# Row maxima from one pass of 64-row matmul pairs and one two-bank reduction, in a self-attention block

## The chip, the cores and the metric

The kernel runs on one NeuronCore of a Trainium2 chip. The metric is the device time of one execution in microseconds, lower is better. The core's engines each run their own program in order and meet through semaphores: TensorE (PE in the rows, its weight loads PEld), VectorE (DVE), ScalarE (ACT), GpSimd (POOL) and SyncE (SP), which here only issues DMAs.

## The reference

The input is 16 images of 512 channels and 32 x 32 pixels, so 1024 tokens. Each goes through a self-attention block with a residual and then through a channel gate, all in float32:

```
qkv  = xt @ W_qkv + b_qkv                 # (1024, 8 heads, 3 * 64)
attn = softmax(q @ k.T * 64 ** -0.5)      # (8, 1024, 1024)
x1   = (attn @ v) @ W_out + b_out + xt
y    = relu6(w_guide @ mean(x1));  y = relu6(bn(w_fuse @ y))
out  = x1 + y[:, :, None, None]
```

The softmax subtracts a maximum per query. Any number near the true row maximum serves, since it cancels in the quotient.

## The kernel before, in words

Float32 accuracy is kept by splitting each operand into a high half (rounded to fp32r) and a low half, and adding three matmuls per product. Every large matmul streams 512 columns.

One image ("batch") after the other is worked on. A batch has eight heads, and a head has 16 units `u` of work: two query halves of 512 columns by eight key tiles of 128. A unit is five matmuls on TensorE: two for the scores of step `g` (`scores`) and three for the attention times values of step `g - 3` (`values`). ScalarE takes the exponential twice (`p_hi`, `p_raw`), VectorE or in units 4, 7, 10, 13 GpSimd subtracts them (`p_low`). Beside these five matmuls `beside(h, u)` hangs other work on fixed units. Every engine walks through the same list in its own program, so the tables set the order on all of them:

- `QK_AT`: in units 0 and 3 the projection of the next head's q and k, half by half: 12 matmuls into the bank `ps_p`, two ScalarE copies (the high halves), two VectorE subtractions (the low halves), and `twice` on SyncE, a DMA that copies the high half of k from partitions 64 to 127 into partitions 0 to 63 of `k_twice`.
- `OUT_AT`: in units 7, 9, 11 and 14 of heads 2 to 6 the output projection of an earlier pair of heads, three matmuls into `ps_p` and a VectorE addition (`out_add`).
- `max`: the row maxima that the next head's softmax subtracts. Sixteen matmuls per head, one per unit, each of 128 queries against 512 keys, into the two banks of `ps_m` in turn. `q_both` holds q high in partitions 0 to 63 and q low in 64 to 127, `k_twice` has k high in both, so one matmul with 128 rows gives (q high + q low) k high. VectorE reduces each bank to a column of `top_half`, and after eight of them a small reduction to `top`. A matmul waits for the reduction two before it.
- `SHIFT1_AT`, `SHIFT0_AT`: a transpose of four columns of `top` (4 x 128, through `ps_p`), which ScalarE negates and a DMA puts into row 64 of `q_shift`, from where the second score matmul adds it.
- `DEN_AT`, `RCP_AT`, `NORM_AT`: the softmax denominators of a finished query half: ScalarE `den` (units 11 and 3), a DMA that spreads the row over partitions, a VectorE reciprocal (units 13 and 5), a DMA to DRAM and one back into `res`, and the VectorE multiplication `normalise` (units 0 and 8). The second half is finished in the head after its own, at units 3, 5 and 8.

Between two batches stands the `SEAM`: the values projection of the next batch (eight `v` of 12 matmuls each), its first head's q and k, the last steps of the old batch and the first 13 maxima of the new one. A register loop runs from head 2 to head 2. In heads 0 and 1 of a batch the tail of the batch before it (last output projections, gate, final addition) lies in the same units.

VectorE's order inside a unit is: `p_low(u - 1)`, then `out_add`, then the maximum, then reciprocal and `normalise`.

Of the kernel before, what the change touches and what calls it, by code (L numbers as in the profile page):

```python
# [10 lines left out]
AX_X = mybir.AxisListType.X  # L11
# [46 lines left out]


def beside(h, u):  # L60
# [7 lines left out]
    if u < MAX_LATE:  # L68
        items.append(("max", h, u + UNITS - MAX_FROM))
    if u >= MAX_FROM and h + 1 < HEADS:  # L70
        items.append(("max", h + 1, u - MAX_FROM))
# [30 lines left out]
def attention_block_kernel(nc, x, w_qkv, b_qkv, w_out, b_out, w_guide, w_fuse, gamma, beta, mean, var, out):  # L102
# [4 lines left out]
    with ExitStack() as ctx:  # L107
# [158 lines left out]
        def _(sp):  # L266
# [788 lines left out]
```

## Time and profile before

| what | us |
|---|---|
| three executions | 4620.06, 4624.58, 4624.91 (median 4624.58) |
| profiled execution, first to last instruction (span) | 4597.6 |
| TensorE busy | 4454.5 (97%), 18,984 matmuls |
| VectorE busy | 3466.6 (75%) |
| ScalarE busy | 2945.0 (64%) |
| GpSimd busy | 1138.6 (25%) |

For the profiled execution the page shows its span. The median of the executions is 27.0 us above it, which is what lies around the first and last instruction. Busy times of TensorE are modelled per matmul (about 0.40 us each), while the next matmul starts 0.23 us after the one before it: with matmuls it is the distance of two starts that tells the cost.

### The profile page before, as it was taken

The numbers are of one execution on the slowest core, as the hardware profiler recorded it, in microseconds if no ns is written. First come the engines' busy times: TensorE is split into PE (matmuls) and PEld (weight loads), VectorE is DVE, ScalarE is ACT, GpSimd is POOL, SyncE is SP. The second block draws the span as 40 slices with busy tenths as digits, with TensorE's granted clock in tenths as the row PEclk, the third lists the DMA queues.
The fourth block names the chain that finished last, engine by engine and source line by source line (L and its number), as shares of the span: only waits on it lengthen the run. The fifth ranks groups of instructions, "written<-read, shape, count | busy, mean of one in ns | idle before, by whom it ended". The sixth has DMA issues, their size and how long they took to land.

```text
span 4597.6 us, 72732 instructions
## 1 busy us (share of the span) xinstructions
PE 4454.5 (97%) x18984; PEld 3495.5 (76%) x18984; DVE 3466.6 (75%) x5841; ACT 2945.0 (64%) x5513; POOL 1138.6 (25%) x777
## 2 busy tenths in 40 slices
PE   7999999999999999999999999999999999999998
PEld 6777777777777777777777777777777777777776
DVE  5877877678677776877878777777777777777786
ACT  5766756667566675766757567566675666657565
POOL 2222312223122231222312223122231222312222
PEclk9999999999999999999999999999999999999998
DMA  2112111121111211112111121111212112111121
GB/s 75 44 40 62 39 46 41 40 60 40 53 34 40 59 44 56 28 40 60 42 59 27 39 63 41 59 28 38 62 43 59 29 36 62 41 58 35 32 62 38
DMA packets 179955, 213.09 MB, mean 46 GB/s; under 512 B 95408, under 2 KB 96944, under 8 KB 179504
## 3 DMA queue, kind: packets, MB, share of 16 engines
q1 hardware_dynamic: 179504, 207.74, 17.2%
q8 instruction: 202, 3.31, 0.3%
q14 instruction: 249, 2.04, 0.2%
HBM read 105.40 MB, written 34.08 MB: 30 GB/s over the span
## 4 chain that ended last, share of the span: by engine, by line
PE 80%; DVE 6%; issue 6%; DMA 5%; ACT 1%; POOL 0%; SPq 0%; DVEq 0%; ACTq 0%; POOLq 0%
PE ps_p L842 22%; PE ps_m L875 9%; PE ps_o L918 8%; PE ps_o L925 8%; PE ps_o L919 8%; PE ps_s L902 8%; PE ps_s L903 8%; PE ps_s L842 8%; DMA res<-rcp_dram 3%; DVE top_half L668 2%; DMA rcp_dram<-rcp_sp 2%; DVE p_lo L707 2%; PE ps_p L881 1%; DVE acc L771 1%; DVE k_low L653 1%
## 5 line engine op out<-in xcount | busy, mean ns | idle before, releaser
L668 DVE TENSOR_REDUCE top_half<-ps_m 128x1 f32<-128x512 f32 x2048 | 1383.7, 685 | 450.7 <-PE ps_m L875 438.7
L531 ACT ACTIVATE p_hi<-ps_s 128x512 fp32r<-128x512 f32 x2048 | 1223.6, 597 | 630.0 <-PE ps_s L903 607.4
L451 POOL TENSOR_TENSOR p_lo<-p_raw,p_hi 128x512 fp32r<-128x512 f32 x512 | 781.8, 1527 | 2219.7 <-ACT p_raw L539 2217.0
L539 ACT ACTIVATE p_raw<-ps_s 128x512 f32<-128x512 f32 x2048 | 1218.7, 595 | 20.3 <-DVE p_lo L707 20.3
L707 DVE TENSOR_TENSOR p_lo<-p_raw,p_hi 128x512 fp32r<-128x512 f32 x1536 | 1130.6, 738 | 66.3 <-issue 34.2
L902 PE MATMUL ps_s<-q_both,k_twice 128*128 128x512 f32 x2048 | 831.6, 406 | 51.4 <-issue 50.5
L918 PE MATMUL ps_o<-p_hi,v_hi 128*128 128x512 f32 x2048 | 815.3, 398 | 20.6 <-DVE res L698 20.6
L925 PE MATMUL ps_o<-p_lo,v_hi 128*128 128x512 f32 x2048 | 817.1, 399 | 7.3 <-DVE p_lo L707 7.2
L875 PE MATMUL ps_m<-k_twice,q_both 128*128 128x512 f32 x2048 | 807.5, 402 | 6.4 <-DVE top_half L668 3.6
L903 PE MATMUL ps_s<-q_shift,k_low 65*128 65x512 f32 x2048 | 813.4, 397 | 0.0
L919 PE MATMUL ps_o<-p_hi,v_lo 128*128 128x512 f32 x2048 | 809.9, 395 | 0.0
L490 ACT ACTIVATE q_both<-ps_p,b_qk 64x512 fp32r<-64x512 f32 x256 | 175.3, 685 | 575.1 <-PE ps_p L842 575.1
L875 PEld LDWEIGHTS ps_m<-k_twice,q_both 128*128 128x128 f32 x2048 | 384.6, 188 | 151.4 <-DVE top_half L668 68.8
L902 PEld LDWEIGHTS ps_s<-q_both,k_twice 128*128 128x128 f32 x2048 | 386.0, 188 | 142.4 <-issue 62.6
L918 PEld LDWEIGHTS ps_o<-p_hi,v_hi 128*128 128x128 f32 x2048 | 390.2, 191 | 118.3 <-DVE res L698 32.2
L925 PEld LDWEIGHTS ps_o<-p_lo,v_hi 128*128 128x128 f32 x2048 | 386.3, 189 | 116.9 <-DVE p_lo L707 27.8
L919 PEld LDWEIGHTS ps_o<-p_hi,v_lo 128*128 128x128 f32 x2048 | 390.6, 191 | 89.5
L842 PE MATMUL ps_p<-x_hi,wqkv_hi 128*128 128x512 f32 x1024 | 416.1, 406 | 33.2 <-DVE wqkv_lo L613 27.3
L903 PEld LDWEIGHTS ps_s<-q_shift,k_low 65*128 65x128 f32 x2048 | 387.0, 189 | 74.8
L439 POOL TENSOR_TENSOR res_lo<-res,res_hi 128x512 fp32r<-128x512 f32 x128 | 165.7, 1294 | 1056.1 <-ACT res_hi L521 1056.1
L842 PE MATMUL ps_p<-x_lo,wqkv_hi 128*128 128x512 f32 x1024 | 407.1, 398 | 0.0
L842 PE MATMUL ps_p<-x_hi,wqkv_lo 128*128 128x512 f32 x1024 | 405.1, 396 | 0.0
(91 smaller groups left out, 4567.1 us busy)
## 6 DMA issues: line engine op xcount, KB each, us to landing
acc<-in_x_dram SPq DMA_DIRECT2D x66, 512.0 KB, 4.8
k_twice<-k_twice SPq DMA_DIRECT2D x256, 128.0 KB, 2.2
q_shift<-q_both SPq DMA_DIRECT2D x256, 128.0 KB
res<-rcp_dram SPq DMA_DIRECT2D x256, 128.0 KB, 3.2
out_dram<-acc SPq DMA_DIRECT2D x64, 512.0 KB, 2.9
x_raw<-in_x_dram SPq DMA_DIRECT2D x120, 256.0 KB, 3.1
q_shift<-top_row SPq DMA_DIRECT2D x256, 2.0 KB
den_sp<-den_rows SPq DMA_DIRECT2D x256, 2.0 KB, 2.0
```

Of the source, the lines that this page charges most:

```text
L451: nc.gpsimd.tensor_tensor(out=p_lo[:, g % LO_BUFS, :], in0=p_raw[:, g % RAW_BUFS, :], in1=p_hi[:, g % HI_BUFS, :].bitcast(F32), op=ALU.sub ...
L531: nc.scalar.activation(p_hi[:, g % HI_BUFS, :], ps_s[:, g % SCORE_BANKS, :], ACT.Exp, scale=SCALE).then_inc(p_hi_done, 1)
L539: nc.scalar.activation(p_raw[:, g % RAW_BUFS, :], ps_s[:, g % SCORE_BANKS, :], ACT.Exp, scale=SCALE).then_inc(p_raw_done, 1)
L668: nc.vector.tensor_reduce(out=top_half[:, h % 2, qt, kh:kh + 1], in_=ps_m[:, i % 2, :], op=ALU.max, axis=AX_X).then_inc(max_done, 1)
L707: nc.vector.tensor_tensor(out=p_lo[:, g % LO_BUFS, :], in0=p_raw[:, g % RAW_BUFS, :], in1=p_hi[:, g % HI_BUFS, :].bitcast(F32), op=ALU.sub ...
L842: done = mm(to, a, c, start=(i == 0), stop=(i == n - 1))
L875: mm(ps_m[:, i % 2, :], q_both[:, h % 2, qt * P:(qt + 1) * P], k_twice[:, h % 2, half_cols[kh]], start=True, stop=True).then_inc(max_ps, 1)
L902: mm(to, k_twice[:, h % 2, keys], q_both[:, h % 2, half_cols[half]], start=True, stop=False)
L903: mm(to, k_low[0:DK + 1, h % 2, keys], q_shift[0:DK + 1, half, :], start=False, stop=True).then_inc(score_ps, 1)
L918: mm(to, v_hi[:, kt, cols], p_hi[:, g % HI_BUFS, :], start=(kt == 0), stop=False)
L919: mm(to, v_lo[:, kt, cols], p_hi[:, g % HI_BUFS, :], start=False, stop=False)
L925: mm(to, v_hi[:, kt, cols], p_lo[:, g % LO_BUFS, :], start=False, stop=(kt == KT - 1)).then_inc(pv_ps, 1)
```

## The change

The row maxima are taken from the high half of q alone. One product (64 rows of q high against k high) then needs only half the rows of the array. So both key halves of a 128-query tile are multiplied by two 64-row matmuls, one in the upper and one in the lower half of the array's rows, into the two banks of `ps_m`, and one VectorE reduction runs over both banks. There are eight such pairs per head instead of sixteen matmuls, in units 6, 8, 9, 10, 13, 15 of the head before and 1 and 3 of the head itself. The small reduction into `top` is gone. A pair uses both banks, so it waits for the reduction of the pair before it. The lower half of the array needs q high in partitions 64 to 127: `twice` issues one more DMA for that, into `q_top`, after a wait for the older head's pairs that still read it. Pair 0 of a head now waits for both halves of k.

```diff
-MAX_ORDER = [(4 * half + qt, kh) for half in range(2) for kh in range(2) for qt in range(4)]
-MAX_FROM = 3
-MAX_LATE = MAX_FROM + len(MAX_ORDER) - UNITS
+MAX_AT = {6: 0, 8: 1, 9: 2, 10: 3, 13: 4, 15: 5}
+MAX_LATE_AT = {1: 6, 3: 7}
...
-        ("max", 12)]
+SEAM = [("qk", 0), ("pv", STEPS - 3), ("v", 0), ("pv", STEPS - 2), ("pv", STEPS - 1), ("v", 1), ("qk", 1), ("v", 2),
+        ("v", 3), ("max", 0), ("v", 4), ("max", 1), ("max", 2), ("v", 5), ("max", 3), ("v", 6), ("shift",), ("max", 4),
+        ("v", 7), ("max", 5)]
...
             def twice(b, h, half, prev=True):
...
+                if h or prev:
+                    sp.wait_ge(max_ps, n_max(b, h * KT + 4 * half + 3 - KT))
+                sp.dma_start(q_top[DK:P, half_cols[half]].bitcast(F32),
+                             q_both[(slice(0, DK), *cols)].bitcast(F32)).then_inc(q_in[half], 16)
...
             def row_max(b, h, i):           # VectorE
-                qt, kh = MAX_ORDER[i]
-                dve.wait_ge(max_ps, n_max(b, h * 2 * KT + i))
-                nc.vector.tensor_reduce(out=top_half[:, h % 2, qt, kh:kh + 1], in_=ps_m[:, i % 2, :],
-                                        op=ALU.max, axis=AX_X).then_inc(max_done, 1)
-                if i % KT == KT - 1:
-                    half = i // KT
-                    dve.wait_ge(max_done, n_max(b, h * 2 * KT + i))
-                    nc.vector.tensor_reduce(out=top[:, h % 2, 4 * half:4 * half + 4],
-                                            in_=top_half[:, h % 2, 4 * half:4 * half + 4, :],
-                                            op=ALU.max, axis=AX_X).then_inc(top_done, 1)
+                dve.wait_ge(max_ps, n_max(b, h * KT + i))
+                nc.vector.tensor_reduce(out=top[:, h % 2, i:i + 1], in_=ps_m[:, :, :],
+                                        op=ALU.max, axis=AX_XY).then_inc(max_done, 1)
...
             def row_max(b, h, i):           # TensorE
-                if i in (0, 4):
-                    pe.wait_ge(qk_lo_done, n_qk(b, 2 * h + i // 4))
-                    pe.wait_ge(k_in[i // 4], n_head_dma(b, h))
-                if h or i >= 2:
-                    pe.wait_ge(max_done, n_max(b, h * 2 * KT + i - 2))
-                mm(ps_m[:, i % 2, :], q_both[:, h % 2, qt * P:(qt + 1) * P],
-                   k_twice[:, h % 2, half_cols[kh]], start=True, stop=True).then_inc(max_ps, 1)
+                if i == 0:
+                    pe.wait_ge(k_in[0], n_head_dma(b, h))
+                    pe.wait_ge(k_in[1], n_head_dma(b, h))
+                if i in (0, 4):
+                    pe.wait_ge(q_in[i // 4], n_head_dma(b, h))
+                if h or i:
+                    pe.wait_ge(max_done, n_max(b, h * KT + i - 1))
+                keys = [k_twice[0:DK, h % 2, half_cols[0]], k_twice[DK:P, h % 2, half_cols[1]]]
+                at = slice(i * P, (i + 1) * P)
+                mm(ps_m[:, 0, :], q_both[0:DK, h % 2, at], keys[0], start=True, stop=True)
+                mm(ps_m[:, 1, :], q_top[DK:P, at], keys[1], start=True, stop=True).then_inc(max_ps, 1)
```

What stands in a row on VectorE from unit 8 to unit 10 of a head with an output projection, first before the change. `top_half<-ps_m` is a maximum, `res<-ps_o,res` is `normalise`, `p_lo` is `p_low`, `acc<-ps_p,acc` is `out_add`, and REGISTER_ALU rows only compute semaphore values:

```order
L668 TENSOR_REDUCE top_half<-ps_m 128x1
L698 TENSOR_TENSOR res<-ps_o,res 64x512
L707 TENSOR_TENSOR p_lo<-p_raw,p_hi 128x512
L680 REGISTER_ALU
L687 TENSOR_TENSOR acc<-ps_p,acc 128x512
L667 REGISTER_ALU
L668 TENSOR_REDUCE top_half<-ps_m 128x1
L707 TENSOR_TENSOR p_lo<-p_raw,p_hi 128x512
L667 REGISTER_ALU
L668 TENSOR_REDUCE top_half<-ps_m 128x1
```

And the same place after the change, where `top<-ps_m` is the reduction of a pair (the first is pair 1, then pairs 2 and 3):

```order
L671 TENSOR_REDUCE top<-ps_m 128x1
L694 TENSOR_TENSOR res<-ps_o,res 64x512
L700 REGISTER_ALU
L703 TENSOR_TENSOR p_lo<-p_raw,p_hi 128x512
L676 REGISTER_ALU
L683 TENSOR_TENSOR acc<-ps_p,acc 128x512
L670 REGISTER_ALU
L671 TENSOR_REDUCE top<-ps_m 128x1
L700 REGISTER_ALU
L703 TENSOR_TENSOR p_lo<-p_raw,p_hi 128x512
L670 REGISTER_ALU
L671 TENSOR_REDUCE top<-ps_m 128x1
```

The sequence of kinds is the same. What moved is what a reduction holds up: the matmul that waits for it is now the next pair, no longer the one after the next.

What SyncE issues around unit 3 to unit 5 of a head, before (`den_sp` is the spread of the denominators, `q_shift<-top_row` the shift row, `rcp_dram` and `res` the way of the reciprocals):

```order
L311 DMA k_twice<-k_twice 64x512
L333 DMA den_sp<-den_rows 128x1x4
L325 DMA q_shift<-top_row 1x4x128
L339 DMA rcp_dram<-rcp_sp 128x4
L342 REGISTER_ALU
L343 DMA res<-rcp_dram 64x512
```

And after (the shift row now lives in unused partitions of `q_shift`):

```order
L310 DMA k_twice<-k_twice 64x512
L314 REGISTER_ALU
L315 DMA q_top<-q_both 64x512
L337 DMA den_sp<-den_rows 128x1x4
L329 DMA q_shift<-q_shift 1x4x128
L343 DMA rcp_dram<-rcp_sp 128x4
L346 REGISTER_ALU
L347 DMA res<-rcp_dram 64x512
```

One DMA is new, and the denominators' DMA stands behind it.

## Rows read from the trace of the kernel before

**Rows 1.** The page: span, and the chain that ended last by engine.
```profile
span 4597.6 us, 72732 instructions
...
PE 80%; DVE 6%; issue 6%; DMA 5%; ACT 1%; POOL 0%; SPq 0%; DVEq 0%; ACTq 0%; POOLq 0%
```

**Rows 2.** Groups by line: form, count | busy, mean ns of one | idle before, releaser.
```profile
L668 DVE TENSOR_REDUCE top_half<-ps_m 128x1 f32<-128x512 f32 x2048 | 1383.7, 685 | 450.7 <-PE ps_m L875 438.7
...
L661 DVE TENSOR_TENSOR v_lo<-ps_s,v_hi 128x512 fp32r<-128x512 f32 x128 | 88.6, 692 | 170.9 <-ACT v_hi L497 170.9
...
L497 ACT ACTIVATE v_hi<-ps_s 128x512 fp32r<-128x512 f32 x128 | 76.7, 599 | 278.8 <-PE ps_s L842 278.8
...
L674 DVE TENSOR_REDUCE top<-top_half 128x4 f32<-128x8 f32 x256 | 41.4, 162 | 8.9
```

**Rows 3.** Who waited for whom: us in total, times, longest.
```profile
DVE res L698 <- DMA res<-rcp_dram: 185.7, 129, 4.6
...
PEld ps_p L881 <- DVE k_low L653: 43.5, 97, 0.5
```

**Rows 4.** Windows, heads 0, 1, 2, 4, 7 with seam: us, busy by engine, PEclk.
```profile
2046.72:2080.16 33.44, 32.49 (x139) 25.11 (x137) 28.17 (x54) 20.89 (x40) 5.16 (x4) 1.00 0.08 17
2080.16:2115.14 34.98, 31.30 (x139) 23.90 (x138) 27.95 (x51) 21.54 (x41) 7.13 (x4) 1.00 0.31 100
2115.14:2148.14 33.00, 32.91 (x134) 25.99 (x135) 24.33 (x41) 21.91 (x42) 8.72 (x6) 0.95 0.27 74
...
2179.30:2210.56 31.26, 31.23 (x136) 24.59 (x134) 25.23 (x43) 22.27 (x43) 8.80 (x6) 1.00 0.12 26
...
2273.91:2330.87 56.96, 55.78 (x240) 44.11 (x239) 34.07 (x55) 29.66 (x56) 15.53 (x11) 1.00 0.15 38
```

**Rows 5.** Timeline of TensorE in head 4: after unit 3's projection, and unit 5's transpose.
```profile
2190.21 0.39 PE L875 MATMUL ps_m<-k_twice,q_both 128*128 128x512 f32 x1
...
2193.40 0.27 PE L881 MATMUL ps_p<-ident,top 128*4 128x128 f32 x1
```

**Rows 6.** Timeline of TensorE and its weight loads around one transpose.
```profile
747.93 0.27 PE L881 MATMUL ps_p<-ident,top 128*4 128x128 f32 x1
...
748.27 0.39 PE L903 MATMUL ps_s<-q_shift,k_low 65*128 65x512 f32 x1
...
747.93 0.19 PEld L902 LDWEIGHTS ps_s<-q_both,k_twice 128*128 128x128 f32 x1
748.04 0.19 PEld L903 LDWEIGHTS ps_s<-q_shift,k_low 65*128 65x128 f32 x1
```

**Rows 7.** Timeline of VectorE in head 4, from `normalise` to the next maximum.
```profile
2200.67 0.69 DVE L698 TENSOR_TENSOR res<-ps_o,res 64x512 f32<-64x512 f32 x1 [1.12 <-DMA res<-rcp_dram]
...
2202.12 0.69 DVE L687 TENSOR_TENSOR acc<-ps_p,acc 128x512 f32<-128x512 f32 x1
2202.73 0.68 DVE L668 TENSOR_REDUCE top_half<-ps_m 128x1 f32<-128x512 f32 x1
```

**Rows 8.** Timeline of SyncE's DMA issues in head 4.
```profile
2192.43 0.51 SPq L333 DMA_DIRECT2D den_sp<-den_rows  x1
2194.63 0.66 SPq L325 DMA_DIRECT2D q_shift<-top_row  x1
2195.50 0.32 SPq L339 DMA_DIRECT2D rcp_dram<-rcp_sp  x1
```

**Rows 9.** The page, DMA issues: KB each, median us from issue to landing.
```profile
k_twice<-k_twice SPq DMA_DIRECT2D x256, 128.0 KB, 2.2
```

**Rows 10.** Windows at and behind an idle stretch of TensorE, and behind two others.
```profile
864.80:866.70 1.90, 0.20 (x2) 0.03 (x1) 0.76 (x2) 0.81 (x2) 1.26 (x1) 1.00 0.45 138
866.80:870.20 3.40, 3.40 (x9) 2.59 (x10) 1.66 (x4) 1.71 (x3) 1.14 (x1) 0.50 0.02 1
...
1723.50:1729.00 5.50, 5.50 (x23) 4.34 (x24) 4.24 (x6) 4.79 (x9) 2.20 (x2) 1.00 0.01 0
...
2578.20:2584.00 5.80, 5.79 (x24) 4.55 (x25) 4.30 (x7) 4.99 (x10) 2.47 (x2) 1.00 0.01 0
```

More of the change, by code:

```diff
@@ L10 @@
 ACT = mybir.ActivationFunctionType
-AX_X = mybir.AxisListType.X
+AX_XY = mybir.AxisListType.XY
 BATCH, C, TOK = 16, 512, 1024
@@ L67, in beside @@
         items.append(("out", h // 2 - 1, h % 2, out_at[u]))
[L68 to L71, printed above, removed]
+    if u in MAX_LATE_AT:
+        items.append(("max", h, MAX_LATE_AT[u]))
+    if u in MAX_AT and h + 1 < HEADS:
+        items.append(("max", h + 1, MAX_AT[u]))
     if u == SHIFT1_AT:
@@ L129, in attention_block_kernel @@
         q_shift = sb("q_shift", [P, 2, HALF], F32R)
+        q_top = sb("q_top", [P, TOK], F32R)
         p_raw = sb("p_raw", [P, RAW_BUFS, HALF])
@@ L205, in attention_block_kernel @@
         max_done = sem("max_done")
-        top_done = sem("top_done")
         p_lo_dve = sem("p_lo_dve")
@@ L220, in attention_block_kernel @@
         k_in = [sem("k_in0"), sem("k_in1")]
+        q_in = [sem("q_in0"), sem("q_in1")]
         shift_in = [sem("shift_in0"), sem("shift_in1")]
@@ L227, in attention_block_kernel @@
         half_cols = [slice(0, HALF), slice(HALF, TOK)]
+        top_row = q_shift[P - 32:P - 28, :, 0:P]
         def rows(h):
@@ L239, in attention_block_kernel @@
         n_v = last(KT)
-        n_max = last(HEADS * 2 * KT)
-        n_top = last(2 * HEADS)
+        n_max = last(HEADS * KT)
         n_step = last(STEPS)
@@ L305, in load_x, with twice @@
                 sp.dma_start(x_raw[:, j % 2, :], x_v[b][:, j // 2, half_cols[j % 2]]).then_inc(x_loaded[j % 2], 16)
-            def twice(b, h, half):
+            def twice(b, h, half, prev=True):
                 sp.wait_ge(qk_hi_done, n_qk(b, 2 * h + half))
@@ L400, in _ @@
             for half in range(2):
-                twice(0, 0, half)
+                twice(0, 0, half, False)
             copy_q(0, 0, 0)
@@ L867, in row_max @@
             def row_max(b, h, i):
-                qt, kh = MAX_ORDER[i]
+                if i == 0:
+                    pe.wait_ge(k_in[0], n_head_dma(b, h))
+                    pe.wait_ge(k_in[1], n_head_dma(b, h))
                 if i in (0, 4):
-                    pe.wait_ge(qk_lo_done, n_qk(b, 2 * h + i // 4))
-                    pe.wait_ge(k_in[i // 4], n_head_dma(b, h))
-                if h or i >= 2:
-                    pe.wait_ge(max_done, n_max(b, h * 2 * KT + i - 2))
-                mm(ps_m[:, i % 2, :], q_both[:, h % 2, qt * P:(qt + 1) * P],
-                   k_twice[:, h % 2, half_cols[kh]], start=True, stop=True).then_inc(max_ps, 1)
+                    pe.wait_ge(q_in[i // 4], n_head_dma(b, h))
[5 more added lines that the diff above has]
+                mm(ps_m[:, 1, :], q_top[DK:P, at], keys[1], start=True, stop=True).then_inc(max_ps, 1)
             def shift(b, h, half, free):
                 free()
-                pe.wait_ge(top_done, n_top(b, 2 * h + half))
+                pe.wait_ge(max_done, n_max(b, h * KT + 4 * half + 3))
                 nc.tensor.transpose(ps_p[0:4, 0:P], top[:, h % 2, 4 * half:4 * half + 4],
```

5 lines of the change are left out of this document (removed).

## The prediction, made before the changed kernel ran

> **What bounds the kernel now.** I read the chain that ended last first: TensorE holds 80% of it, 97% of the span is TensorE busy, and no other engine holds more than 6% [rows 1]. Next came the windows of single heads: head 4 of batch 7 takes 31.26 us and TensorE has no idle time to speak of in it, while VectorE is busy for 25.23 us, 81% [rows 4]. Then the distance of two matmul starts: 748.04 to 748.27, so 0.23 us for 512 columns [rows 6]. A head from 2 to 6 has 80 matmuls of the units, 24 of the projection, 12 of the output projection, 16 maxima and two transposes: 132 x 0.231 = 30.5 us, 0.2 for the transposes, some 0.5 of short waits. So such a head is a stream of matmuls, and each one taken out is worth 0.23 us, as long as nothing behind TensorE is late. VectorE, in order and 81% busy, is what could be late. Last I read VectorE's and SyncE's rows around `normalise`, the one place in a head where VectorE waits for a DMA: 185.7 us in 129 waits [rows 3], 1.12 us of it in head 4 [rows 7].
>
> **What a pair costs on TensorE.** No 64-row pair is in the trace. Perfectly side by side it costs one stream, 0.23; one after the other 0.46 as before. In between: the only rows where the array changes its tile shape are the transposes (128*4 among 128*128). A transpose starts at 747.93 and the next full matmul streams from 748.04, when the load behind it starts: 0.11 in all [rows 6]. A quarter of 512 columns is 0.06 of it, so both changes of shape and what they hold up cost 0.05. I take 0.23 + 0.05 = 0.28 for a pair, between 0.23 and 0.46. With 0.28, eight pairs cost 2.2 where sixteen matmuls cost 3.7, and 1.5 us per head are offered.
> The Trainium skill ("TensorEngine Tiling (Array Packing)", Key Properties) says that changing the tiling mode, not just the tile, drains TensorE; these transposes change it and show no more than the 0.05. The skill ("TensorE: Matmul & The Clock Gate", Measured speedup vs the span model) has two packed tiles end about 4 ns after one; by that a pair is 0.23, and the sum below 30 us lower, as an estimate.
>
> **What a reduction costs.** One bank of 512 takes 685 ns, the small one of 8 elements 162 [rows 2]: 1.04 ns per element, so 1024 elements take 1.22 us. VectorE's busy time falls by 2048 x 0.685 + 256 x 0.162 - 1024 x 1.22 = 180 us, but VectorE's busy time is not what ends anything. What matters is that one reduction now occupies VectorE for 1.22 us at a stretch, and that the next pair waits for it, where before a matmul waited for the reduction two earlier.
>
> **Where the gain goes: pair 3 in unit 10.** I follow head 4, counted from the end of the projection in unit 3, E = 2190.21 [rows 5].
> - Unit 5's transpose starts at 2193.40, E + 3.2 [rows 5]: it waits for the k_low subtraction, 43.5 us in 97 such waits [rows 3]. ScalarE's copies and VectorE's two subtractions behind E are untouched, so it stays at E + 3.2. TensorE is there after pair 7 and ten matmuls, E + 2.6: a new wait of 0.6.
> - The denominators' DMA is issued at E + 2.2, the shift row at E + 4.4, the reciprocals' DMA right behind it at E + 5.3, and `normalise` starts at 2200.67, E + 10.46 [rows 7, 8]. The new `q_top` DMA takes about 0.5 us of SyncE ahead of the denominators (one such issue is 0.51 [rows 8]); the reciprocals have that room, since their issue stands behind the shift row, which is not later. I keep E + 10.4.
> - VectorE then goes through `p_low`, `out_add` and the maximum in order: 2.06 us from `normalise` to the maximum [rows 7]. The last step of it is 0.61, the two before 0.72; I take 1.9 over all heads. Then 1.22 for the reduction of pair 2. Pair 3 can start at E + 10.4 + 1.9 + 1.22 + 0.05 = E + 13.55.
> - TensorE reaches pair 3 after 41 matmuls (9.5), four pairs (1.1), the transpose and its wait (0.7): E + 11.3. So it waits 2.25 us, every head. All pairs ahead of it and the 0.6 are swallowed by this wait.
> - From pair 3 to the next E lie 75 matmuls (17.3), a transpose (0.1), four pairs (1.1): 18.55. The period is 32.1 us, against 31.26: **+0.84** per head, five heads.
> What else the wait holds up: unit 11 and all scores behind it, as TensorE is in order; ScalarE and GpSimd have slack there. Before, VectorE was as late, but maxima could lie two deep.
>
> **The other parts of a batch.** Head 0 has no `normalise` in unit 8: 16 x 0.231 - 8 x 0.28 = 1.5 less, of which the transpose's wait takes 0.6, and what is saved up to unit 6 (0.3) goes into the wait there for the old batch's last result: -0.6. Head 1 (34.98 [rows 4]) has no output projection: the chain is shorter by 0.65, its wait is under 1 us, the additions of the gate on VectorE cost 0.5: -0.4. Head 7 has two pairs for three maxima: about nothing. In the seam 13 maxima (3.0) become six pairs (1.7), but pairs 1 and 2 stand side by side behind `v` 4. VectorE must first do that `v`'s low half behind ScalarE's copy (0.2 + 0.60 + 0.69 [rows 2]) and then pair 1 (1.22), so pair 2 waits 2.45: +1.1 (56.96 [rows 4]). Sum per batch: -0.6 - 0.4 + 5 x 0.84 + 1.1 = +4.3; times 16 is **+69 us**.
>
> **The clock.** After an idle stretch of TensorE of 1.9 us at 864.80 the granted clock is 0.50 (the 1.2 GHz level) for 3.4 us; behind two like it (1721 and 2576) it stays at 1.00 [rows 10]. Head 2, which begins at a loop's turn, shows 0.95 and takes 33.00 us instead of 31.26: 1.7 for such a drop [rows 4]. The change makes six waits above 2 us per batch. By one in three: 6 x 16 x 1.7 / 3 = **+54 us**; the bounds are 0 and 163.
>
> **At nothing:** pair 0's wait for both k halves (the second lands at about E + 1.6 + 2.2 [rows 9], pair 0 comes at about E + 4.5; 0.7 of cover, and behind it the wait in unit 10 swallows it); the 256 new DMAs of 128 KB (DMA share 0.12 in head 4 [rows 4]).
>
> **Sum.** 4597.6 + 69 + 54 = 4721 us of span; the median lies 27.0 above the span, so 4748 against 4624.58, **+2.7%**. A difference of 0.2% (9 us) is about what can be told from none.
>
> **Rivals.**
> - The pairs don't run side by side (0.46): 0.18 more on 38 pairs per batch that count (four in each of heads 1 to 6, eight in head 0, six in the seam): +109, 4857. For it: each weight load in rows 6 starts only with the matmul ahead of it, and a second load of 0.11 behind the first one's matmul would already make the pair 0.34. Against it: the two use different rows and banks.
> - The clock drops behind every wait: +109 too, 4857. For and against: one of three in rows 10.
> - Faster: VectorE is not late at pair 3. It decides at E + 11.3: `normalise`, `p_low`, `out_add` and the reduction would have to end 2.25 us earlier. Then a head is 32.1 - 2.25 = 29.85 (-1.4), head 1 -1.2, the rest as above: -7.7 per batch, -123, no drop of the clock: 4502. For it: VectorE has 180 us less to do. Against it: its order is kept, and rows 7 show `normalise` waiting for a DMA whose start hangs on E.
> - No change: only the DMA lands earlier. VectorE ends pair 1 at E + 9.45, then 1.9 and 1.22 give pair 3 at E + 12.6, a head of 31.15, and with few drops of the clock about 4620.
>
> **How the numbers follow.** The likeliest case, wait and pair as worked out, gets 0.55 and its own range is 4630 to 4810 (pair at 0.23: -30; no drop of the clock: -54; 0.3 us of the chain per head: 24 each way). Pairs in a row 0.13, clock always 0.10, faster 0.14, no change 0.08. The range 4610 to 4860 leaves out the faster case and the upper half of the two at 4857. Faster by over 0.2%: 0.14 and half of 0.08, 0.18; within: the other half and the low edge of the likeliest, 0.06; slower: 0.76.
>
> **What would show it.** A wait of TensorE on the two-bank reduction of some 2 us in unit 10 of heads 2 to 6, ended by VectorE; `normalise` still starting about 10.4 us behind E; heads of about 32 us; 1.22 us per reduction; 0.28 from a pair's first start to the next matmul's stream; a wait of 2.4 at the seam's third pair; more stretches with a granted clock of 0.50. I am wrong if `normalise` starts by E + 8 or the pair costs twice what I take.

## The result, and the profile after

The changed kernel takes 4920.20 us (median of 4 runs, 4919.65 to 4925.06), beside 4622.32 us (4619.48 to 4624.91) for the kernel before: a ratio of 1.0646, 95% interval 1.063 to 1.0661, 298 us slower. Forecast were 4748 us, 123 slower, and a range of 4610 to 4860. Slower was right; the time lies 60 us above the range.

The page of the profile after, its span and the chain that ended last, answers to [rows 1]:

```profile
span 4923.2 us, 73020 instructions
...
PE 69%; DVE 9%; issue 8%; DMA 8%; ACT 4%; SPq 1%; DVEq 0%; POOL 0%; ACTq 0%; POOLq 0%
```

TensorE's part of the chain falls from 80% to 69%, and what it loses goes to VectorE, DMA and ScalarE (3 points each) and to "issue" (2), time in which nothing that the profile shows was waited for. The last of these is the trail that matters below. The profiled execution as a whole took 4925.06 us, 1.9 more than its span; and in the later runs of the kernel before the two lie 1.8 to 2.8 us apart as well. So the 27 us between the span and the median of before did not lie around the instructions, as was said ahead of the prediction, but between one execution and another. Later runs of the kernel before had medians of 4604.66 to 4610.36 us, which is why every comparison here is a ratio to its own runs of before.

The groups by line, as in [rows 2] (form, count | busy, mean ns of one | idle before, releaser). L671 is the two-bank maximum, L874 and L875 are the pair, L901 the first scores matmul, which often follows a pair; PEld are weight loads:

```profile
L671 DVE TENSOR_REDUCE top<-ps_m 128x1 f32<-128x1024 f32 x1024 | 1249.5, 1220 | 376.9 <-PE ps_m L875 366.9
L901 PEld LDWEIGHTS ps_s<-q_both,k_twice 128*128 128x128 f32 x2048 | 385.1, 188 | 317.5 <-issue 264.1 <-ACT p_raw L543 3.2
L874 PEld LDWEIGHTS ps_m<-k_twice,q_both 64*128 64x128 f32 x1024 | 188.1, 184 | 496.2 <-issue 321.3 <-DVE top L671 174.9
```

The waits, as in [rows 3] (us in total, times, longest; L694 is `normalise`, L880 the transpose):

```profile
DVE res L694 <- DMA res<-rcp_dram: 225.4, 192, 3.7
...
PE ps_m L874 <- DVE top L671: 121.2, 111, 2.1
...
PE ps_p L880 <- DVE k_low L657: 45.7, 112, 0.4
```

The waits named are the forecast ones: the pair on the two-bank maximum, the transpose on `k_low`. But they come to 167 us on TensorE, while the two weight loads L874 and L901 stand 321 and 264 us for "issue". Before the change the latter load stood so for 62.6 us, the load of a maximum not at all.

Heads 0, 1, 2, 4 and 7 with the seam of batch 7, as in [rows 4]:

```profile
2192.22:2226.95 34.73, 34.00 (x140) 22.97 (x138) 26.16 (x43) 21.12 (x40) 5.14 (x4) 1.00 0.11 24
2226.95:2264.95 38.00, 31.84 (x141) 22.27 (x139) 29.12 (x41) 21.61 (x41) 6.48 (x4) 0.97 0.32 99
2264.95:2300.74 35.79, 34.58 (x134) 24.29 (x134) 24.05 (x30) 22.69 (x42) 8.43 (x6) 0.94 0.25 75
2334.14:2367.82 33.68, 32.46 (x137) 22.74 (x135) 25.77 (x32) 22.76 (x43) 8.44 (x6) 1.00 0.15 32
2436.02:2496.83 60.81, 58.17 (x242) 43.38 (x240) 33.94 (x44) 30.06 (x56) 14.24 (x11) 0.97 0.18 40
```

Every head is longer: +1.3, +3.0, +2.8, +2.4 and +3.9 us. In head 4, at full clock, TensorE is busy for 1.2 us more than before, although half of its maxima now stream beside the other half.

Now one pair of head 4, TensorE's matmuls first, then its weight loads (start us, us):

```profile
2349.71 0.40 PE L924 MATMUL ps_o<-p_lo,v_hi 128*128 128x512 f32 x1
2350.03 0.49 PE L874 MATMUL ps_m<-k_twice,q_both 64*128 64x512 f32 x1
2350.04 0.49 PE L875 MATMUL ps_m<-k_twice,q_top 64*128 64x512 f32 x1
2350.46 0.50 PE L901 MATMUL ps_s<-q_both,k_twice 128*128 128x512 f32 x1
2350.79 0.40 PE L902 MATMUL ps_s<-q_shift,k_low 65*128 65x512 f32 x1
```
```profile
2350.03 0.18 PEld L874 LDWEIGHTS ps_m<-k_twice,q_both 64*128 64x128 f32 x1 [0.37 <-issue]
2350.03 0.18 PEld L875 LDWEIGHTS ps_m<-k_twice,q_top 64*128 64x128 f32 x1
2350.45 0.19 PEld L901 LDWEIGHTS ps_s<-q_both,k_twice 128*128 128x128 f32 x1 [0.24 <-issue]
2350.56 0.19 PEld L902 LDWEIGHTS ps_s<-q_shift,k_low 65*128 65x128 f32 x1
```

The two matmuls do run side by side: 0.01 us apart. But from L924 to L902 pass 1.08 us, where two full matmuls (L924 and L901) stand for 0.46: the visit costs **0.62 us**, not 0.28. Read it from the loads. L924's stream of 0.23 is over at 2349.94; the pair's loads start at 2350.03, 0.09 later. The pair then takes 0.42 to L901's load, and L902's load, which goes with the start of L901's stream, is 0.11 behind that. So the visit is read as a pause of 0.09, an exposed load of 0.11, the stream of 0.23, another pause of 0.09 and another exposed load of 0.11: 0.63. The sum is what the starts show; the split is worked out from the loads. In the 108 such visits without a wait between 1800 and 2700 us of the span the median is 0.63. No wait of another engine is in it, hence "issue". A transpose takes 0.11 in all [rows 6].

The chain to pair 3 of the same head: on TensorE the last matmul of unit 3's projection, the transpose of unit 5, and pair 3; on VectorE the steps between.

```profile
2344.80 0.39 PE L838 MATMUL ps_p<-x_hi,wqkv_lo 128*128 128x512 f32 x1
...
2348.56 0.27 PE L880 MATMUL ps_p<-ident,top 128*4 128x128 f32 x1 [0.43 <-DVE k_low L657]
...
2358.80 0.49 PE L874 MATMUL ps_m<-k_twice,q_both 64*128 64x512 f32 x1 [0.79 <-DVE top L671]
```
```profile
2355.48 0.69 DVE L694 TENSOR_TENSOR res<-ps_o,res 64x512 f32<-64x512 f32 x1
2356.20 0.69 DVE L703 TENSOR_TENSOR p_lo<-p_raw,p_hi 128x512 fp32r<-128x512 f32 x1
2356.93 0.69 DVE L683 TENSOR_TENSOR acc<-ps_p,acc 128x512 f32<-128x512 f32 x1
2357.54 1.21 DVE L671 TENSOR_REDUCE top<-ps_m 128x1 f32<-128x1024 f32 x1
```

With E = 2344.80 + 0.23 = 2345.03, the transpose is at E + 3.5, `normalise` at E + 10.45, pair 3 at E + 13.77. The forecast had E + 3.2, 10.4 and 13.55. The wait at pair 3 is 0.79, where 2.25 was forecast.

The seam, batch 7, pairs 1 and 2:

```profile
2482.07 0.50 PE L874 MATMUL ps_m<-k_twice,q_both 64*128 64x512 f32 x1
...
2484.68 0.79 PE L874 MATMUL ps_m<-k_twice,q_both 64*128 64x512 f32 x1 [2.12 <-DVE top L671]
```

Pair 2 comes 2.61 us behind pair 1 and waits for 2.12 of it, where a wait of 2.45 was forecast; behind it the granted clock is 0.50 for 3.3 us, and the matmul shows 0.79.

### The profile page after: what moved, and what is told of

It is laid out like the page before. It is cut to its first block, busy times and chain, and to the rows that moved or that the text cites. A ratio compares the mean times of both kernels' runs of the same rounds, so it can differ in the third digit from the quotient of the medians.

```text
span 4923.2 us, 73020 instructions
## 1 busy us (share of the span) xinstructions
PE 4632.1 (94%) x18984; PEld 3271.4 (66%) x18984; DVE 3443.9 (70%) x4561; ACT 2990.1 (61%) x5513; POOL 1111.6 (23%) x777
## 4 chain that ended last, share of the span: by engine, by line
PE 69%; DVE 9%; issue 8%; DMA 8%; ACT 4%; SPq 1%; DVEq 0%; POOL 0%; ACTq 0%; POOLq 0%
PE ps_p L838 20%; PE ps_s L901 8%; PE ps_s L838 8%; PE ps_o L924 6%; PE ps_m L874 6%; PE ps_o L917 6%; PE ps_s L902 6%; PE ps_o L918 6%; DMA res<-rcp_dram 5%; DVE top L671 4%; DMA rcp_dram<-rcp_sp 3%; DVE k_low L657 1%; ACT p_raw L543 1%; DVE p_lo L703 1%; DVE q_both L653 1%
## 5 line engine op out<-in xcount | busy, mean ns | idle before, releaser
L671 DVE TENSOR_REDUCE top<-ps_m 128x1 f32<-128x1024 f32 x1024 | 1249.5, 1220 | 376.9 <-PE ps_m L875 366.9
L455 POOL TENSOR_TENSOR p_lo<-p_raw,p_hi 128x512 fp32r<-128x512 f32 x512 | 760.5, 1485 | 2496.0 <-ACT p_raw L543 2495.4
L703 DVE TENSOR_TENSOR p_lo<-p_raw,p_hi 128x512 fp32r<-128x512 f32 x1536 | 1168.7, 770 | 109.2 <-ACT p_raw L543 59.2
L901 PE MATMUL ps_s<-q_both,k_twice 128*128 128x512 f32 x2048 | 925.9, 452 | 55.0 <-issue 55.0
L924 PE MATMUL ps_o<-p_lo,v_hi 128*128 128x512 f32 x2048 | 817.7, 399 | 6.8 <-DVE p_lo L703 6.4
L902 PE MATMUL ps_s<-q_shift,k_low 65*128 65x512 f32 x2048 | 817.1, 399 | 0.0
L874 PE MATMUL ps_m<-k_twice,q_both 64*128 64x512 f32 x1024 | 510.9, 499 | 121.3 <-DVE top L671 121.2
L901 PEld LDWEIGHTS ps_s<-q_both,k_twice 128*128 128x128 f32 x2048 | 385.1, 188 | 317.5 <-issue 264.1
L874 PEld LDWEIGHTS ps_m<-k_twice,q_both 64*128 64x128 f32 x1024 | 188.1, 184 | 496.2 <-issue 321.3
L875 PE MATMUL ps_m<-k_twice,q_top 64*128 64x512 f32 x1024 | 511.8, 500 | 0.0
L924 PEld LDWEIGHTS ps_o<-p_lo,v_hi 128*128 128x128 f32 x2048 | 387.5, 189 | 114.8 <-DVE p_lo L703 25.6
L902 PEld LDWEIGHTS ps_s<-q_shift,k_low 65*128 65x128 f32 x2048 | 389.2, 190 | 39.5
```

The costliest lines, as they stand in the source:

```text
L455: nc.gpsimd.tensor_tensor(out=p_lo[:, g % LO_BUFS, :], in0=p_raw[:, g % RAW_BUFS, :], in1=p_hi[:, g % HI_BUFS, :].bitcast(F32), op=ALU.sub ...
L671: nc.vector.tensor_reduce(out=top[:, h % 2, i:i + 1], in_=ps_m[:, :, :], op=ALU.max, axis=AX_XY).then_inc(max_done, 1)
L703: nc.vector.tensor_tensor(out=p_lo[:, g % LO_BUFS, :], in0=p_raw[:, g % RAW_BUFS, :], in1=p_hi[:, g % HI_BUFS, :].bitcast(F32), op=ALU.sub ...
L874: mm(ps_m[:, 0, :], q_both[0:DK, h % 2, at], keys[0], start=True, stop=True)
L901: mm(to, k_twice[:, h % 2, keys], q_both[:, h % 2, half_cols[half]], start=True, stop=False)
L902: mm(to, k_low[0:DK + 1, h % 2, keys], q_shift[0:DK + 1, half, :], start=False, stop=True).then_inc(score_ps, 1)
```

## The experiments

The theory was that the pair's price is the change of row shape (A), with the waits as the prediction had them (C). The rivals: the time is lost in waits of the new order whatever the shape (B), or the placing side by side is what fails. Each kernel ran beside the kernel before.

**Full rows in the changed kernel's order.** Each pair becomes two 128-row matmuls.

```diff
-                mm(ps_m[:, 0, :], q_both[0:DK, h % 2, at], keys[0], start=True, stop=True)
-                mm(ps_m[:, 1, :], q_top[DK:P, at], keys[1], start=True, stop=True).then_inc(max_ps, 1)
+                mm(ps_m[:, 0, :], q_both[:, h % 2, at], k_twice[:, h % 2, half_cols[0]], start=True, stop=True)
+                mm(ps_m[:, 1, :], q_both[:, h % 2, at], k_twice[:, h % 2, half_cols[1]],
+                   start=True, stop=True).then_inc(max_ps, 1)
```

> Two theories of why the changed kernel came out at 4920 us and not at the forecast 4748. Theory A (row shape): TensorE drains and loads its weights in the open each time it goes from 128-row to 64-row matmuls and back, so that a pair costs 0.62 us where 0.28 was forecast. Theory B (waits): the pair is dear because it stands between two waits of the single pair of banks, whatever its shape. This kernel keeps the changed kernel's order, waits and two-bank maxima, and makes each pair of two 128-row matmuls (high and low halves of q, as before the change). By A a pair falls from 0.62 to 0.46 us, and 38 of 64 pairs of a batch count in full: -0.16 x 38 x 16 = -97 us, 4823 us (4790 to 4850), and the weight load that follows a pair starts before the pair has ended. By B it stays within 20 us of 4920. By the prediction's own price of 0.28 us for the pair it would be slower than the changed kernel by 0.18 x 38 x 16 = 109 us.

Measured: 4838.41 us, 1.051 of before (1.0493 to 1.0528), so 1.3% or some 63 us faster than the changed kernel. It is outside B's 20 us and falls short of A's -97 (the time as such lies in A's range, but the kernel before was 18 us faster too). A pair streams for twice as long, and the kernel is faster. One pair of head 4:

```profile
2296.53 0.40 PE L925 MATMUL ps_o<-p_lo,v_hi 128*128 128x512 f32 x1
...
2297.46 0.40 PE L903 MATMUL ps_s<-q_shift,k_low 65*128 65x512 f32 x1
```

0.93 - 0.46 = 0.47 us in place of 0.62, as A has it, and the weight load behind the pair starts at 2297.01, before the pair has ended. TensorE's waits for VectorE grow at the same time (146.4 us at the pair in place of 121.2, 69.1 at the transpose in place of 45.7), which returns 49 us of what the shape saves. And 5.1% remain that 64-row matmuls have no part in.

**64 rows in the order of before.** Nothing but the row count of the 2048 maxima changes.

```diff
-                mm(ps_m[:, i % 2, :], q_both[:, h % 2, qt * P:(qt + 1) * P],
-                   k_twice[:, h % 2, half_cols[kh]], start=True, stop=True).then_inc(max_ps, 1)
+                mm(ps_m[:, i % 2, :], q_both[0:DK, h % 2, qt * P:(qt + 1) * P],
+                   k_twice[0:DK, h % 2, half_cols[kh]], start=True, stop=True).then_inc(max_ps, 1)
```

> The kernel before the change, in its own order and with its own 16 maxima a head, but each maximum's matmul reads 64 rows (the high half of q alone) and not 128. Left out: the low half of q in the maxima, which moves the shift of the exponent a little. Nothing but the row count of 2048 matmuls differs. By theory A (row shape) each of them pays two drains (0.09 and 0.08 us) and two weight loads in the open (0.11 us each): 0.39 x 2048 = +799 us, about 5420 us (5250 to 5450, since some of it falls into idle time of TensorE). By theory B (waits of the two-bank order) nothing changes: 4622 us, within 10 us. If it was the placing of two matmuls side by side, and not the change of row count, that cost the time, nothing changes here either.

Measured: 5302.92 us, 1.1513 (1.147 to 1.1557), +698 us. Half of the rows, the same columns, no second tile, the same order, and 15% more time, inside A's range. TensorE's timeline in head 4 of batch 7:

```profile
2515.21 0.39 PE L925 MATMUL ps_o<-p_lo,v_hi 128*128 128x512 f32 x1
2515.53 0.50 PE L875 MATMUL ps_m<-k_twice,q_both 64*128 64x512 f32 x1
2515.96 0.50 PE L902 MATMUL ps_s<-q_both,k_twice 128*128 128x512 f32 x1
2516.30 0.40 PE L903 MATMUL ps_s<-q_shift,k_low 65*128 65x512 f32 x1
```

1.09 us from L925 to L903, less 0.46 for L925 and L902: one 64-row matmul costs 0.63, as much as two side by side. So the second tile is free and the visit is dear. B falls as the whole account, and so does the theory that the placing fails.

**65 rows in the order of before.** The same edit with `0:DK + 1`.

> The kernel before the change in its own order, with 65 rows in each maximum's matmul in place of 128 (and of the 64 that cost 15%). Left out: 63 of the 64 rows of the low half of q in the maxima. If what costs time is the going over to a 64-row tile of the array (the scores' second matmul, which reads 65 rows, comes 0.23 us behind its neighbour of 128 rows and shows no such price): 1.000 of the kernel before, within 0.003. If any change of the row count between neighbours costs a drain and an exposed load: 1.15, as with 64 rows.

Measured: 4631.88 us, 1.0046 (1.003 to 1.0063). One row more takes away 14.7 of the 15.1%. The group shows the row count and hardly any wait:

```profile
L875 PE MATMUL ps_m<-k_twice,q_both 65*128 65x512 f32 x2048 | 814.8, 405 | 5.8 <-DVE top_half L668 3.6
```

It is not a row count other than the neighbour's that costs time, but 64 rows in place of 65 or 128. The remaining 0.5% (21 us) lies outside the expected 0.3%. The starts show part of it: such a maximum takes 0.24 us here and 0.23 before (medians of over 200 each between 1800 and 2700 us), and the lower clock lasts 122 us in place of 98.

**One after the other.** The changed kernel with both matmuls of a pair in rows 0 to 63.

```diff
-                mm(ps_m[:, 1, :], q_top[DK:P, at], keys[1], start=True, stop=True).then_inc(max_ps, 1)
+                mm(ps_m[:, 1, :], q_both[0:DK, h % 2, at], k_twice[0:DK, h % 2, half_cols[1]],
+                   start=True, stop=True).then_inc(max_ps, 1)
```

> The changed kernel with the side-by-side placing alone undone: both 64-row matmuls of a pair read rows 0 to 63, so they go one after the other in the same rows of the array and compute the same maxima; order, waits, transfers and VectorE's work stay. Theory A (a visit to 64-row matmuls pays for going in and coming back, and two matmuls beside each other share one stream): a pair becomes 0.39 + 2 x 0.23 = 0.85 us in place of 0.62, so 0.23 x 38 to 64 pairs x 16 = 140 to 235 us slower than the changed kernel, 1.095 to 1.115 of the kernel before. Rival (side by side brings nothing, since the second matmul waits in some other way): no slower than the changed kernel, 1.0646 of the kernel before. If each 64-row matmul pays for itself, also behind another of its kind: 2 x 0.62 = 1.24 us a pair, over 1.14.

Measured: 5181.45 us, 1.1248 (1.1226 to 1.127). One visit of head 4:

```profile
2468.73 0.40 PE L925 MATMUL ps_o<-p_lo,v_hi 128*128 128x512 f32 x1
2469.05 0.49 PE L874 MATMUL ps_m<-k_twice,q_both 64*128 64x512 f32 x1
2469.39 0.39 PE L875 MATMUL ps_m<-k_twice,q_both 64*128 64x512 f32 x1
...
2470.05 0.40 PE L903 MATMUL ps_s<-q_shift,k_low 65*128 65x512 f32 x1
```

1.32 - 0.46 = 0.86 us, as expected (0.85): inside the visit the second matmul pays its stream and no more. Placing two tiles side by side saves one stream of 0.24, as it should. The time is above the expected range (1.095 to 1.115). The mean granted clock is 0.969, where the changed kernel had 0.983: the lower level lasts 327 us in place of 174, and half of the difference, 76 us or 1.7%, would bring the time into the range.

**One matmul a pair.** The full-row kernel with the first bank's matmul alone; the second half of the keys is left out.

```diff
-                mm(ps_m[:, 0, :], q_both[:, h % 2, at], k_twice[:, h % 2, half_cols[0]], start=True, stop=True)
-                mm(ps_m[:, 1, :], q_both[:, h % 2, at], k_twice[:, h % 2, half_cols[1]],
-                   start=True, stop=True).then_inc(max_ps, 1)
+                mm(ps_m[:, 0, :], q_both[:, h % 2, at], k_twice[:, h % 2, half_cols[0]], start=True,
+                   stop=True).then_inc(max_ps, 1) if not first_pair else mm(
...
+                if first_pair:
+                    mm(ps_m[:, 1, :], q_both[:, h % 2, at], k_twice[:, h % 2, half_cols[1]],
+                       start=True, stop=True).then_inc(max_ps, 1)
+                    first_pair.clear()
```

> The changed kernel's order, waits and two-bank maxima with one 128-row matmul for each pair, into the first bank alone; the second bank is written once, at the start. Left out: the second half of the keys in the maxima. It bounds what the pair's matmuls cost in this order: a pair is then 0.23 us, as cheap as the forecast's 0.28. By theory A the period of heads 2 to 6 goes from 33.9 to 32.0 us (13.55 + 17.4 + 4 x 0.23 = 31.9, the prediction's own sum): -0.39 x 38 x 16 = -237 us, about 4683 us (4640 to 4760). By theory B it is no faster than the kernel with two 128-row matmuls in each pair, within 20 us.

Measured: 4748.18 us, 1.031 (1.0289 to 1.0331): 3.2% or some 155 us less than the changed kernel, not the 237 in the middle. The time lies inside the bounds (4640 to 4760); taken by the ratio it is just outside. Its waits, of TensorE on VectorE:

```profile
PE ps_m L874 <- DVE top L671: 199.2, 176, 3.3
PE ps_p L887 <- DVE k_low L657: 68.9, 112, 0.6
```

Cheaper pairs bring TensorE to the same waits earlier: they grow by 78 and 23 us, and the mean granted clock falls to 0.975. So this order is slower than before even if a pair costs a single stream. Theory B, no faster than with full rows, falls here too.

**A later `normalise`.** `NORM_AT` and `RES_AT` of the changed kernel, a unit later each.

```diff
-DEN_AT, RCP_AT, NORM_AT, RES_AT = (11, 3), (13, 5), (0, 8), (1, 9)
+DEN_AT, RCP_AT, NORM_AT, RES_AT = (11, 3), (13, 5), (0, 9), (1, 10)
```

> The changed kernel with the two normalise steps on VectorE one unit later in its list (units 9 and 10 of the next head in place of 8 and 9), so that pair 2's maximum goes ahead of the normalise that waits for the reciprocal's transfer. The order of the matmuls is the same. By theory C (the chain of the prediction: normalise at E + 10.45, then pair 2's maximum, then pair 3 sets the period) the wait of about 1 us at pair 3 goes down to some 0.3 us in heads 2 to 6, and about as much in heads 1 and 7: 0.7 x 7 x 16 = -78 us, about 4840 us (4820 to 4880). By its rival (what is saved at pair 3 is waited for at the next pair or at the transpose) it stays at 4920 us, within 15 us.

Measured: 4908.86 us, 1.0658 (1.0641 to 1.0676): no faster, the rival holds. Its waits on TensorE:

```profile
PE ps_m L874 <- DVE top L671: 45.5, 43, 2.1
PE ps_p L880 <- DVE acc L683: 31.6, 80, 0.5
```

The wait at the pair fell by 76 us, as foretold; 32 of them come back at the second transpose, and the lower clock lasts 25 us longer, which takes 13. Some 31 remain that the rows do not place. VectorE in head 4 shows why a later `normalise` frees so little: from pair 2's maximum to the addition that frees the transpose's bank it has no pause, and `normalise` is in that row either way.

```profile
2339.19 1.21 DVE L671 TENSOR_REDUCE top<-ps_m 128x1 f32<-128x1024 f32 x1
2340.44 0.69 DVE L694 TENSOR_TENSOR res<-ps_o,res 64x512 f32<-64x512 f32 x1
2341.16 1.53 DVE L703 TENSOR_TENSOR p_lo<-p_raw,p_hi 128x512 fp32r<-128x512 f32 x1
2342.72 1.22 DVE L671 TENSOR_REDUCE top<-ps_m 128x1 f32<-128x1024 f32 x1
2343.86 0.68 DVE L683 TENSOR_TENSOR acc<-ps_p,acc 128x512 f32<-128x512 f32 x1
```

So it is VectorE's list as a whole that holds TensorE up here, and not the one step that happened to stand last in it.

**Half of each bank.** The changed kernel with the maximum over 256 of each bank's 512 columns (half of the keys left out).

```diff
-                nc.vector.tensor_reduce(out=top[:, h % 2, i:i + 1], in_=ps_m[:, :, :],
+                nc.vector.tensor_reduce(out=top[:, h % 2, i:i + 1], in_=ps_m[:, :, 0:HALF // 2],
```

> The changed kernel with VectorE's maximum over the first 256 columns of each of the two banks in place of all 512. Left out: half of the keys in the maxima; TensorE's work and all orders stay. A maximum should take about 0.69 us in place of 1.22 (as the one-bank maximum of 512 columns before). Theory C2 (VectorE's whole list from pair 1's maximum to the second transpose of a head is one chain with no slack, so that a later normalise only moved the wait): the wait at pair 3 or the transposes goes down by 0.53 us a maximum on that chain, two of them a head, and about 1 us in the seam: 0.5 x 2 x 7 + 1 = 8 us a batch, 128 us, 1.037 of the kernel before (1.028 to 1.050). Rival (only the row shape costs time, and the waits are made up elsewhere): within 0.005 of the changed kernel's 1.0646.

Measured: 4807.84 us, 1.0431 (1.0414 to 1.0449): 2.0% or 99 us less than the changed kernel, inside the range of that theory.

```profile
PE ps_m L874 <- DVE top L671: 61.7, 86, 1.6
```

The waits at the pair are halved, those of the transpose for `k_low` all but gone (1.7 us). With TensorE's matmuls untouched this is the share of VectorE's long maxima in the loss: they cost 99 us against maxima of 0.69 us.

**Without the copies.** The full-row kernel without `q_top`'s transfers, SyncE's waits ahead of them and TensorE's waits for them; shown is SyncE's part.

```diff
-                if h or prev:
-
-                    sp.wait_ge(max_ps, n_max(b, h * KT + 4 * half + 3 - KT))
-                sp.dma_start(q_top[DK:P, half_cols[half]].bitcast(F32),
-                             q_both[(slice(0, DK), *cols)].bitcast(F32)).then_inc(q_in[half], 16)
```

> The kernel with two 128-row matmuls in each pair (1.051 of the kernel before), without the copies of q into rows 64 to 127 that its matmuls do not read, and without SyncE's waits for them. The prediction priced these transfers at nothing. If that is right: 1.051 within 0.003. If they held up SyncE's other transfers or the pairs: 1.045 or less.

Measured: 4825.63 us, 1.0472 (1.0454 to 1.0489), beside 1.051 (1.0493 to 1.0528) with them. The two come from different comparisons and their intervals just miss each other: the copies cost about 0.4%, some 17 us, where the prediction had nothing, between the two expectations (1.048 to 1.054 for nothing, 1.045 or less for a cost). VectorE's wait for the denominators' DMA, which stands behind the copies on SyncE, is 66.8 us with them and 1.3 us without (68.1 in the changed kernel, 18.4 before). But TensorE waits as long at the pair (146.4 and 144.2 us), so how this reaches the total is not shown.

**One part of the change alone: pairs in the old order.** The kernel before, maxima of one bank each, but matmuls issued two at a time, side by side, with the copies they need. The second kernel has the same order with full rows.

```diff
-                if h or i >= 2:
-                    pe.wait_ge(max_done, n_max(b, h * 2 * KT + i - 2))
-                mm(ps_m[:, i % 2, :], q_both[:, h % 2, qt * P:(qt + 1) * P],
-                   k_twice[:, h % 2, half_cols[kh]], start=True, stop=True).then_inc(max_ps, 1)
+                if i % 2:
+                    return
...
+                if h or i:
+                    pe.wait_ge(max_done, n_max(b, h * 2 * KT + i - 1))
+                qt, kh = MAX_ORDER[i]
+                at = [slice(t * P, (t + 1) * P) for t in (qt, qt + 1)]
+                mm(ps_m[:, 0, :], q_both[0:DK, h % 2, at[0]], k_twice[0:DK, h % 2, half_cols[kh]],
+                   start=True, stop=True).then_inc(max_ps, 1)
+                mm(ps_m[:, 1, :], q_top[DK:P, at[1]], k_twice[DK:P, h % 2, half_cols[kh]],
+                   start=True, stop=True).then_inc(max_ps, 1)
```

> One part of the change alone: the kernel before with its own order and its own one-bank maxima on VectorE, but with two maxima's matmuls at a time issued as 64-row matmuls side by side (query tiles i and i + 1 against the same half of the keys), and with the copies of q that this needs. Left out, as in the change: the low half of q in the maxima. TensorE bounds this order nearly everywhere, so all 1024 pairs count. Theory A (0.62 us a pair, where the two full matmuls took 0.46): 0.16 x 1024 = +164 us, and some clock loss, 1.036 of the kernel before (1.030 to 1.055). By the prediction's price of 0.28: -0.18 x 1024 = -184 us, 0.960, faster than both kernels. Theory B (the loss of the change is all in the waits of its new order): 0.96 to 1.00.

> The same order, waits and copies of q, with the two matmuls of each pair as full 128-row matmuls (high and low halves of q, as before the change). Its only differences from the kernel before are that the matmuls go two at a time, with the wait for both banks, and the copies of q. If neither costs anything: 1.000 of the kernel before, within 0.004; then the difference to the kernel with side-by-side pairs is the row shape alone (0.16 x 1024 = 164 us, 0.035, by theory A). If the pairing or the copies hold TensorE up: over 1.005, and that part must be taken off the other kernel's loss too.

Measured: 4954.26 us side by side, 1.0754 (1.0736 to 1.0772); 4970.29 us with full rows, 1.079 (1.0769 to 1.0812). Both expectations missed, mine of 1.036 and of 1.000 alike. Full rows, the old maxima, the old order, and 7.9% more, because the matmuls go two at a time (the copies, which this kernel also has, were about 0.4% above). VectorE and then TensorE of the full-row one, head 4 of batch 7 (L674 is a maximum, L886 and L888 a pair):

```profile
2362.77 0.69 DVE L674 TENSOR_REDUCE top_half<-ps_m 128x1 f32<-128x512 f32 x1 [0.43 <-PE ps_m L886]
2363.96 0.74 DVE L655 SCALAR_TENSOR_TENSOR q_both<-ps_p,b_qk,q_both 64x512 fp32r<-64x512 f32 x1 [0.50 <-ACT k_twice L498]
2364.72 0.76 DVE L659 SCALAR_TENSOR_TENSOR k_low<-ps_p,b_qk,k_twice 64x512 fp32r<-64x512 f32 x1
...
2366.23 0.69 DVE L674 TENSOR_REDUCE top_half<-ps_m 128x1 f32<-128x512 f32 x1
```
```profile
2362.57 0.39 PE L888 MATMUL ps_m<-k_twice,q_both 128*128 128x512 f32 x1
...
2366.97 0.50 PE L886 MATMUL ps_m<-k_twice,q_both 128*128 128x512 f32 x1 [1.70 <-DVE top_half L674]
```

The second bank's maximum stands in VectorE's list behind the two subtractions that follow the projection and a `p_low`, and the next pair needs both banks: 1.70 us of idle TensorE, where the kernel before had sent a single matmul into the bank that was free. Two banks of which one is always free carry this lag; two banks filled and freed together do not. Over the run TensorE waits 290.7 us at the pairs, where it waited 3.6 us before. Between the two kernels the shape's price does not show in the time (4954.26 / 4970.29 = 0.997 with 64 rows), but it is there in the starts: the median visit without a wait is 0.63 with 64 rows and 0.46 with full rows. What hides it are longer waits with full rows (290.7 against 261.5 us) and a lower clock (0.965 against 0.983; half of the 353 and 171 us at the lower level differ by 91).

No run points to a version that beats the kernel before; the cheapest pair there can be, one stream, is 3.1% slower in the changed order.

## Why the prediction was wrong, step by step

- **The pair's price is the step that failed.** "I take 0.23 + 0.05 = 0.28 for a pair": it is 0.62, above both bounds that were set (0.23 and 0.46) and above the "twice what I take" that was named as a sign of being wrong. The 0.05 came from the transposes [rows 6], which read 128 rows and write 4 columns; these rows show no change of *row* shape. Nearer were the scores' 65-row matmuls in the same rows, 0.23 behind their neighbours, which would have priced the change at nothing; no row of before could show what 64 rows cost, and the price should have had a wide bound above. The Trainium skill ("TensorEngine Tiling (Array Packing)", Key Properties) was cited ahead of it: changing the tiling mode drains TensorE. The trace agrees: a pause of 0.09 us on each side of the visit. It was set aside with the words that the transposes change the mode too; no run shows that they do. The other page cited from the Trainium skill ("TensorE: Matmul & The Clock Gate", Measured speedup vs the span model) has a pack of two end about 4 ns after one matmul alone. The trace agrees here as well, with starts 0.01 us apart: inside the visit the second tile is free.
- **Put right, that term gives most of the size.** On the 38 pairs per batch that the prediction counted, 0.34 more is 0.34 x 38 x 16 = +207, and 4748 + 207 = 4955, beside 4920; from span to span, without the 27 us, it is 4928 beside 4923.2. That it comes so near is partly luck: in batch 7 head 1 and the seam lie 2.1 and 0.7 us above their corrected terms, head 0 lies 0.8 below, and the clock's term of 54 / 16 = 3.4 is added to heads whose measured windows already hold it. With 0.46 a pair its own figure was 4857, or 1.050 of 4624.58, beside the 1.051 of the full-row kernel. With 0.23 it is 4718, 1.020, beside 1.031. So the sum is near at all three prices, but too steep: waits shrink as pairs become dear, and grow as they become cheap (121, 146 and 199 us at the pair).
- **The chain to pair 3 held, the wait at its end did not.** `normalise` at E + 10.45 for 10.4, pair 3 at E + 13.77 for 13.55, the reduction 1.220 us for 1.22, the transpose's wait 0.43 for 0.6. TensorE reached pair 3 at E + 13.0 and not 11.3; the four pairs ahead account for 4 x 0.34 = 1.4 of that. So the wait was 0.79 and not 2.25. The formula 13.55 + 17.4 + 4P gives 33.4 with P = 0.62, and head 4 took 33.68.
- **What the wait means was only half seen.** The prediction made `normalise` and its DMA the cause. The later `normalise` brings no time, as VectorE's list behind pair 2's maximum has no pause either way, and the halved maxima show that the two-bank maxima cost 99 us. The 180 us less of VectorE's work are 195 by their own terms, and its busy time fell by 23 us (3466.6 to 3443.9); nothing in the sum hung on it.
- **Head 1 was missed:** -0.4 forecast, +3.02 measured, of which four counted pairs are 1.36. TensorE waits there 2.0 us for VectorE at pair 3 and the two transposes, where the head had none, and its mean granted clock falls to 0.97. Head 0, with 1.29 - 8 x 0.34 = -1.4 for -0.6, was better.
- **The seam** (+1.1): 3.85 less six pairs' 2.04 is +1.8, at a granted clock of 0.97; the wait itself was 2.12 for 2.45. The two pairs in head 7's own units, which the forecast put at nothing, are 2 x 0.34 = 0.7 of it.
- **The clock** (+54, bounds 0 to 163): the mean granted clock fell from 0.990 to 0.983. The records have the lower level for 98 us before (18 stretches) and for 174 after (36). Half of the 76 us more is +38 us lost. That this lies near 54 is luck: six waits above 2 us per batch were forecast, one in three with a drop, but TensorE waits that long for the two-bank maximum only 17 times in the run, one per batch and one more, and the clock drops behind 14 of these.
- **Copies at nothing:** about 0.4% with full rows, if the two comparisons may be set side by side. The forecast had room for the reciprocals behind the new DMA; VectorE's wait for the denominators grew all the same.

What stays open: by how much the waits would shrink in an order planned around 0.62, how the copies reach the total, and why a maximum of 65 rows takes 0.01 us longer than one of 128.

## What to carry to other kernels

Price a packed matmul by the visit and not by the tile: here going to 64-row tiles and back cost 0.39 us on top of the stream, for one matmul or for two, so a visit pays only if it saves more than that, and one stream of 0.23, which is what a pair here saves, is too little. Before a change fuses two buffers into one larger one, look in the consumer's list for what stands between the two releases; it becomes a wait of the producer. And when a chain with a late step is mended, ask whether the list behind it is full, as then the wait only moves.

## What the runs showed of the hardware that was not expected

- 64 rows cost 15.1% and 65 rows 0.5% in the same place of the same kernel. Weight loads of neighbours with 65 and 128 rows start with the stream ahead of them (the load at 748.04 is 0.23 ahead of its matmul at 748.27 [rows 6]); at a change to 64 rows the load starts 0.09 us behind the end of that stream.
- The granted clock can fall without a wait in TensorE's records. In the kernel with 64 rows in the old order (windows: us, busy of TensorE, weight loads, VectorE, ScalarE and GpSimd, PEclk):

```profile
1096.30:1127.00 30.70, 30.70 (x67) 18.80 (x68) 13.86 (x27) 10.62 (x20) 3.79 (x3) 0.50 0.39 141
...
1090.00:1096.30 6.30, 6.30 (x29) 4.04 (x29) 4.81 (x10) 4.25 (x9) 1.54 (x2) 1.00 0.16 25
```

TensorE counts as busy for all of the 6.30 us ahead of the fall and for all of the 30.70 us at the 1.2 GHz level. But busy times are modelled and cover the pauses of the visits: from 1090.17 to 1096.14 its timeline has 17 matmuls of 512 columns (3.9 us at 0.23), a transpose and eight matmuls of one column in 6.0 us, so for about a third of the time nothing large streamed. The prediction had tied such falls to waits alone. Why this one lasted 30.70 us is not shown.
